# Value projections moved between the mixing products, and four smaller reorderings, in a two-layer attention and mixture-of-experts kernel

### Which function is being tuned?

```python
x = x + tanh(g_xattn[0]) * _L0_xattn_ref(_layernorm(x), ctx_768, ...)   # 16 heads of 16
x = x + tanh(g_ffn[0])   * _L0_ffn_ref(_layernorm(x), ...)              # 8 experts, top 2, expm rotations
x = x + tanh(g_xattn[1]) * _L1_xattn_ref(_layernorm(x), ctx_768, ...)   # 16 heads of 64, LoRA, 4 IPA tokens
x = x + tanh(g_ffn[1])   * _L1_ffn_ref(_layernorm(x), ...)              # shared expert + 8 experts, top 2

# in _L0_ffn_ref, behind the experts
for i in range(NROT):                      # NROT = 3
    moe_out = moe_out @ expm(gens[i])
gate = sigmoid(concat([abel_out, moe_out]) @ gc_w + gc_b)
return residual + abel_out * (1.0 - gate) + moe_out * gate

# in _L1_xattn_ref
q_in = x @ Wq + _lora(x, ...)
k_in = org_ctx @ Wk + _lora(org_ctx, ...)
v_in = org_ctx @ Wv + _lora(org_ctx, ...)  # does not depend on x
out = _attention(q_in, k_in, v_in) + IPA_SCALE * _attention(q_in, ipa_ctx @ Wk_ipa, ipa_ctx @ Wv_ipa)
return out @ Wo + bo + _lora(out, ...)
```

### Which lines change?

Five things change places; no arithmetic is added or taken away.

1. The six value units of batch 0 of layer 1 leave the prologue. On PE each follows one of the mixing products 1 to 6; its two read-outs follow on ACT and DVE in the same stage. The value weights (part 2) are loaded first, ahead of the IPA weights and the other parts.
2. In the layer-1 attention the ten units from the second query on are placed one half-step earlier.
3. The transposition of the expert bias (PE) goes in front of the last of the eight "abel" products, and on DVE the first scaling of the generators goes ahead of the bias copies.
4. On DVE the low cut of the first gathered tile goes ahead of the rest of the exponentials' setup and of the scaled identities.
5. In layer 0 GpSimd adds the output bias to X behind the query masks of batch 1, not ahead of those of batch 0, and the bias is loaded behind three more chunks of context and weights.

```diff
         else:
-            at = dict(enumerate((0, 2, 3, 4, 5, 6, 7, 8, 9, 10, 11, 12, 13, 13, 14, 15, 15)))
+            at = dict(enumerate((0, 1, 2, 3, 4, 5, 6, 7, 8, 9, 10, 12, 13, 13, 14, 15, 15)))
             out_at = {0: 5, 1: 9, 2: 11}
...
         def merged_sync(sp, parts, done):
-            if parts[0] == 1:
+            if parts[0] == 2:
...
         def prologue_units(L):
-            ahead = L.k_units if L.index else []
-            rest = L.q_units + L.v_units + L.i_units if L.index else L.front
+            ahead = L.v_units + L.k_units if L.index else []
             found, done = [], 0
-            for n, u in enumerate(ahead + rest):
+            for n, u in enumerate(ahead + [u for u in L.front if u not in ahead]):
...
             for _, kind, u, n, ns, _ in prologue_units(L):
-                if l and u == L.v_units[0]:
-                    pe.wait_ge(s["routed_in"][0], 16 * len(HOMES0) * E + 32)
                 unit(kind, u, n, ns, 0, 0)
...
-                out_bias_gpsimd(pool, 0)
                 masks(0, 0)
                 for b in range(B):
                     for n in range(pieces_by(b), pieces_by(b + 1)):
                         if b + 1 < B and n == pieces_by(b) + 2:
                             masks(b + 1, b + 1)
+                            if b == 0:
+                                out_bias_gpsimd(pool, 0)
...
-        FIRST_K = len(L1.k_units)
-        ahead_units = L1.k_units
+        FIRST_V, FIRST_K = len(L1.v_units), len(L1.v_units) + len(L1.k_units)
+        ahead_units = L1.v_units + L1.k_units
...
             if n == 0:
+                pe.wait_ge(s["routed_in"][0], 16 * len(HOMES0) * E + 32)
                 pe.wait_ge(s["below_set"], 2)
+            if n == FIRST_V:
                 pe.wait_ge(s["e_in"], 32 + 32)
...
                 if b == 5:
                     table_tensor(pe, 0)
+                if b == B - 1:
+                    bias_turn_tensor(pe)
...
         def tiles0_vector(dve):
-            cut_x0_vector(dve, 0)
             for i in range(NT + 1):
...
                 mm.then_inc(s["f_mm_0"], 1)
+                if 1 <= b <= FIRST_V:
+                    ahead_tensor(pe, b - 1)
...
                 if b >= 1:
                     gate(b - 1)
+                if 2 <= b:
+                    ahead_vector(dve, b - 2)
             gate(B - 1)
...
             chunks_sync(sp, 2, NE)
+            sp.wait_ge(s["chunk_lo"], 1)
+            chunks_sync(sp, NE, NE + 3)
             for l in range(2):
                 o = ROW[f"bo{l}"][0]
                 sp.dma_start(out_bias[:, l, :], ...).then_inc(s["w1_in"], 16)
-            sp.wait_ge(s["chunk_lo"], 1)
-            chunks_sync(sp, NE, NE + 3)
...
+            merged_sync(sp, (2,), s["routed_in"][0])
             own_sync(sp)
             merged_sync(sp, (1,), s["e_in"])
             merged_sync(sp, (0, 3), s["w1_in"])
-            merged_sync(sp, (2,), s["routed_in"][0])
...
             turn_scalar(act, 2)
+            for n in range(FIRST_V):
+                ahead_scalar(act, n)
             mix_scalar(act)
             ipa_scalar(act)
-            for n in range(3):
+            for n in range(FIRST_V, FIRST_V + 3):
                 ahead_scalar(act, n)
...
+            expm_first_vector(dve)
             bias_vector(dve)
-            expm_first_vector(dve)
+            cut_x0_vector(dve, 0)
             expm_rest_vector(dve)
             eyes_vector(dve)
             tiles0_vector(dve)
```

More of the change, by code:

```diff
@@ L785, in front_done @@
             if isinstance(bs, int) and bs == 0:
-                ahead = len(L.k_units)
-                return last if L.index == 0 else {"q": ahead + len(L.q_units), "k": ahead + len(L.q_units),
-                                                  "v": ahead + len(L.q_units) + len(L.v_units), "i": len(L.front)}[which]
+                ahead = len(L.v_units) + len(L.k_units)
+                return last if L.index == 0 else {"v": len(L.v_units), "q": ahead + len(L.q_units),
+                                                  "k": ahead + len(L.q_units), "i": len(L.front)}[which]
             if bs == 1 and isinstance(bv, int):
@@ L1867, in rows_gpsimd, with bias_turn_tensor, bias_tensor @@
                     scatter(i - 2)
-        def bias_tensor(pe):
+        def bias_turn_tensor(pe):
             pe.transpose(pb[0][0:E * NM, 0:128], b1[:, :, :].rearrange("p e m -> p (e m)"), identf[:, :])\
               .then_inc(s["bias_mm"], 1)
+        def bias_tensor(pe):
             pe.wait_ge(s["bias_set"], 1)
@@ L2545, in _ @@
             turn_scalar(act, 2)
+            for n in range(FIRST_V):
+                ahead_scalar(act, n)
             mix_scalar(act)
             ipa_scalar(act)
-            for n in range(3):
+            for n in range(FIRST_V, FIRST_V + 3):
                 ahead_scalar(act, n)
             norm_scalar(act, 3)
-            for n in range(3, FIRST_K):
+            for n in range(FIRST_V + 3, FIRST_K):
                 ahead_scalar(act, n)
@@ L2593, in _ @@
             dve.wait_ge(s["ffn"], FFN0)
-            norm_vector(dve, 3, X, Y, (0, 3))
+            norm_vector(dve, 3, X, Y, (FIRST_V, FIRST_V + 3))
             ipa_vector(dve)
-            for n in range(3, FIRST_K):
+            for n in range(FIRST_V + 3, FIRST_K):
                 ahead_vector(dve, n)
@@ L2628, in _ @@
             ipa_tensor(pe)
-            for n in range(FIRST_K):
+            for n in range(FIRST_V, FIRST_K):
                 ahead_tensor(pe, n)
```

### Where does the old version spend its time?

How to read it: one execution, slowest core, us unless ns; L and a number is a source line. 1 busy time by engine, 2 the same in 40 slices (tenths; PEclk the granted TensorE clock), 3 DMA queues, 4 the chain that set the end, 5 groups by cost and what they waited for, 6 DMA issues and landing times.

```text
span 983.5 us, 21996 instructions
## 1 busy us (share of the span) xinstructions
PE 861.8 (88%) x7463; PEld 682.4 (69%) x7463; DVE 668.6 (68%) x1532; ACT 497.5 (51%) x1058; POOL 500.8 (51%) x525
## 2 busy tenths in 40 slices
PE   1789999999897999977679899898998976999994
PEld 1579988888775877755456677676776766666663
DVE  6487766666875768776657677777787777743333
ACT  4365555555533645542356655656556553334441
POOL 4779999998512324211126745556455562124420
PEclk9899999999856999998799999999999998999997
DMA  5423333347382225447002222222221248911114
GB/s 174 158 87 95 107 113 107 116 149 240 124 293 78 65 81 156 136 124 262 29 23 87 66 66 87 66 86 74 76 86 63 66 139 270 351 39 55 59 45 129
DMA packets 81485, 113.73 MB, mean 116 GB/s; under 512 B 7786, under 2 KB 60083, under 8 KB 81284
## 3 DMA queue, kind: packets, MB, share of 16 engines
q1 hardware_dynamic: 75556, 99.92, 32.0%
q0 software_dynamic: 4032, 11.02, 3.7%
q10 hardware_dynamic: 1824, 1.84, 0.5%
HBM read 75.78 MB, written 36.96 MB: 115 GB/s over the span
## 4 chain that ended last, share of the span: by engine, by line
PE 51%; DVE 15%; POOL 13%; issue 8%; ACT 6%; DMA 6%; SPq 0%; ACTq 0%; DVEq 0%; POOLq 0%
PE sp L892 5%; PE tp L906 5%; PE pb L850 5%; POOL Z L1296 4%; PE sp L2053 4%; PE tp L2053 3%; POOL Z L1304 3%; PE pb L2083 3%; POOL qz L1373 3%; PE tp L2278 3%; PE pb L871 3%; PE pb L844 3%; PE sp L1909 2%; ACT ST L1041 2%; PE pb L1927 2%
## 5 line engine op out<-in xcount | busy, mean ns | idle before, releaser
L1048 ACT ACTIVATE ST<-tp 125x672 f32<-125x672 f32 (+1 forms) x128 | 93.4, 730 | 156.3 <-PE tp L906 156.3
L892 PE MATMUL sp<-KT,qz 128*112 128x375 f16 (+1 forms) x768 | 118.5, 333 | 32.7 <-ACT ST L1041 21.2
L1296 POOL TENSOR_SCALAR Z<-Z 128x512 f32<-128x512 f32 x94 | 140.9, 1499 | 4.4 <-DMA Z<-in_moe 4.2
L906 PEld LDWEIGHTS tp<-identf,ST 112*125 112x125 f32 x768 | 98.5, 191 | 24.2 <-issue 14.3
L906 PE MATMUL tp<-identf,ST 112*125 112x112 f32 x768 | 111.6, 282 | 4.3 <-POOL ST L1404 3.3
L1304 POOL TENSOR_TENSOR Z<-Z 128x512 f16<-128x512 f32 x94 | 111.0, 1181 | 6.2
L892 PEld LDWEIGHTS sp<-KT,qz 128*112 128x112 f16 (+1 forms) x768 | 66.9, 129 | 63.7 <-ACT ST L1041 29.5
L1857 POOL DMA_INDIRECT back<-ST,slot_row x42 | 43.6, 1039 | 127.8 <-ACT ST L1967 67.1
L1851 POOL DMA_INDIRECT ST<-rows,slot_from x42 | 41.5, 988 | 93.6 <-DVE slot_weight L1836 52.7
L1177 DVE TENSOR_SCALAR_CACHE_REDUCE ST<-sp 112x375 f32<-112x375 f32 x128 | 65.0, 545 | 35.2 <-PE sp L892 35.1
L1404 POOL TENSOR_TENSOR ST<-pn,sums 112x8 f32<-112x8 f32 x64 | 12.9, 201 | 142.6 <-ACT ST L1041 142.6
(11 more groups left out here) (352 smaller groups left out, 1993.1 us busy)
## 6 DMA issues: line engine op xcount, KB each, us to landing
Z<-in_moe SPq DMA_DIRECT2D x86, 256.0 KB, 3.1
cut_scratch<-Z SPq DMA_DIRECT2D x86, 256.0 KB, 2.6
KT<-cut_scratch SPq DMA_DIRECT2D x16, 384.0 KB, 7.8
W<-cut_scratch SPq DMA_DIRECT2D x8, 512.0 KB, 5.6
W<-cut_scratch SPq DMA_DIRECT2D x32, 128.0 KB
W<-w_scratch SPq DMA_DIRECT2D x6, 512.0 KB, 8.8
V<-cut_scratch SPq DMA_DIRECT2D x8, 384.0 KB
own_scratch<-Z SPq DMA_DIRECT2D x8, 256.0 KB, 3.6
```

The source lines that it names most:

```text
L892: mm = pe.matmul(SB_[j][0:S, 0:L.keys], q, kT[bs % 2][qb][r, t, 0:L.keys], start=(n == 0), stop=(n == 2))
L906: mm = pe.transpose(TB_[j][0:CHUNK, c * S:(c + 1) * S], P_[:, st % 2, j, c * CHUNK:(c + 1) * CHUNK], identf[0:S, 0:S])
L1048: act.activation(PT[:, st % 2, :, 0, :] if l else PT0[:, st % 2, :, :], TP2[0:CHUNK, :, 0:NCH * S], ACT.Copy)\
L1296: pool.tensor_scalar(whole, whole, WS, None, ALU.mult).then_inc(s["cut_up"], 1)
```

### How fast was the old version?

| what | value |
|---|---|
| time, median of 3 runs | 988.82 us |
| profiled execution: its own time, its span | 985.29 us, 983.5 us |
| PE busy / DVE / ACT / POOL | 88% / 68% / 51% / 51% |
| mean granted TensorE clock | 0.945 |
| chain that ended last: PE / DVE / POOL / issue | 51% / 15% / 13% / 8% |
| attention of layer 1, 568.54 to 771.48 us (five batches): PE busy | 189.85 of 202.94 us |
| mixing, 453.70 to 461.20 us: PE busy, granted clock | 7.50 of 7.50 us, 0.70 |
| norm between mixing and queries, 461.20 to 480.00 us: PE busy | 12.57 of 18.80 us |
| prologue of layer 1, 480.00 to 500.00 us: PE busy, granted clock | 16.20 of 20.00 us, 0.78 |

### What was expected?

TensorE was taken as nearly the limit in layer-1 attention, busy 189.85 of 202.94 us over five batches. Terms: 5.5 + 4 - 0.5 = 9 us off, giving 980 us, 0.9% faster; range 968 to 990.

### Faster or slower?

Faster: a run takes 1.1% less time than it did.

The kernel after takes 981.3 us, the median of 20 runs (967.12 to 993.7); before it takes 988.51 us, the median of 20 (978.87 to 996.02). The ratio of the times is 0.9888, with a 95% interval from 0.9863 to 0.9913: by this ratio the kernel after is 11 us faster. The ratio on record takes fast runs alone and is not the quotient of the two medians, which are 7.2 us or 0.7% apart. The forecast was 980 us and 0.9% faster.

The account below looks back on a forecast made before the run.

Parts of the forecast that it names:

- the term of the sum that was mis-sized: Layer-1 attention: units placed one half-step earlier save 0.8 us for each of seven batches, 5.5 us off.
- The mechanism behind that term: Layer-1 attention: second query unit fills most of the scores' wait of up to 1.5 us; part of the idle returns later.
- The start of the routed stage: Start of the routed stage: PE's first expert product waits for the first tile's low cut; placed earlier, about 4 us off.
- The value units: Layer-1 prologue and mixing: 6.5 us leave the path before the IPA unit, 6.6 us come back on the PE-bound mixing.
- The clock item: Behind the queries of layer 1: with less work there the clock may rise later, 0 to 1 us lost.
- the slower alternative: Mixing: value weights land after the second product, clock stays half through the units, 8 us more, 992 us; slower 0.03.
- The bias sum: Layer 0: it moves into GpSimd's 5 us wait for the third masks, so it costs nothing.

### Why was the prediction right?

The sum came out right: 0.9% or 9 us faster was forecast; the ratio is 0.9888, 1.1% faster, and the medians of 20 runs are 7.2 us apart. Its parts did not all come out right, and that they met so near is in part luck. The attention gave about 4 us more than forecast. The traces show 14.6 us less from the end of layer 0 to the last scatter, and the timed runs 7 to 11 us in all, so that 4 to 7 us are lost somewhere in a typical run, for which the forecast had no term.

The main cause is the placement in the attention of layer 1. With only the ten units placed one half-step earlier the kernel took 980.85 us against 987.92, and the stretch from the first scores to the last IPA unit 260.2 us in place of 269.9; the kernel after has the same 260.2. A steady batch takes 39.45 us in place of 40.59. The forecast had 0.8 us for each of seven batches and 5.5 in all. A steady batch gave 1.13. The IPA unit itself stands one half-step earlier, so that about 0.6 of the 9.7 us is a shift of the mark and no time saved: from the first scores of the first batch to those of the eighth it took 276.1 us in place of 285.2, 9.1 less. Five steady batches are 5.7 of these; the other 3.4 lie in the first two batches, 78.8 us in place of 82.2, which the term sized as ordinary ones. This is the term of the sum that was mis-sized.

The mechanism behind that term was right only in part. The prediction said that the second query unit, put into the empty half-step, fills PE's wait for the exponentials, and that part of the idle comes back later. It does fill it (1.38 us before, 0.20 after), but the first pair of heads takes 4.75 us either way, and its scores still wait for the exponentials at the end, which set it; filling a wait that something else bounds shortens nothing at that place. What the move gives is elsewhere. With the query unit moved alone a batch takes 39.87 us: its read-outs on ScalarE and VectorE are done one pair earlier, and the third pair loses the 0.70 us in which the output transposition waited for VectorE's key read-out (5.00 to 4.38 us). With the keys and the IPA unit moved alone a batch takes 40.67 us, since the query unit and two keys now crowd one pair (4.56 to 6.06 us) and eat the gain of the sixth pair, which loses a key unit (7.19 to 6.39 us). Only both together give 1.13 us: 0.62 in the third pair and 0.79 in the sixth, less 0.28 in the second. Keys moved without the query gain nothing (988.49 us against 987.84), and the query without the keys gains two thirds of the attention's time in the trace; the timed runs, 980.3 us against 987.84 with an interval of the ratio of 0.9923 to 1.0002, do not tell it from nothing or from the whole.

The start of the routed stage was forecast at 4 us and gave 4.2. The row of the low cut behind the generator scalings and the identities said where the path lay, and with this order changed alone the first gather and the first expert product stand 7.5 us apart in place of 12.0; the kernel took 984.32 us against 987.92, ratio 0.9944.

The value units were forecast to give back about what they take: 6.6 us on the mixing against 6.5 off the prologue, and up to 1 us for the clock. After the change the mixing's start and the norm's first statistics are 19.1 us apart in place of 13.0, the first query product and the IPA unit 6.5 in place of 13.6, and the IPA unit with the start of the scores takes 1.4 us more. With the units moved alone the time was 989.36 us against 987.92, interval of the ratio 0.9983 to 1.0048. The move of matmuls from one PE-bound place on the path to another is a wash. The clock item is seen as well: between 502.6 and 510 us the granted clock was 0.54, where it had been 1.00 behind the start of the same unit before, and the IPA unit took 3.12 us in place of 1.77. The condition of the slower alternative that was named, 992 us with value weights that land late, did not come about: PE went from the second mixing product to the first value unit without a wait.

The bias sum was said to cost nothing since it fits into GpSimd's idle of 5 us ahead of the third masks. That step failed: it looked at GpSimd only. The sum of 4.51 us holds VectorE: a cut of one row by 784 elements took 5.01 us beside it in place of 0.95, and ended 0.8 us behind it. In its old place the sum held a cut too (2.46 us beside it, 0.69 without, and the first query masks begin 1.7 us earlier). With this part alone moved the kernel took 991.73 us against 987.92, ratio 1.0025 with an interval of 0.9986 to 1.0064, so a cost is not shown, and one of over 0.7% is excluded; the mean granted clock of its ten runs, 0.9395 for 0.9439, leans to one of 3 to 4 us, an estimate, though with only the value units moved it was low as well, 0.9384. The 11 us by which layer 0 is longer in the profile after are no measure of it: over the profiles of all eight kernels layer 0 ended between 272.5 and 284.9 us, the earliest at a granted clock of 0.96 and 0.94 between 40 and 100 us, the latest at 0.80 and 0.77, and the latest of all was a kernel that left the sum in place. The profile before happened to be the earliest of them. Whether the held cut makes the fall of the clock in layer 0 more frequent, and whether that is what is missing from the 14.6 us, stays open; it would take many profiles of either kernel.

The Trainium skill, "SBUF — State Buffer", section "Who interferes with whom", says that a VectorE instruction with two SBUF inputs contends with a GpSimd instruction that reads SBUF, and that the one that comes second is blocked for the whole of the other. This case's trace agrees: the cut of 0.95 us that began 0.33 us behind the sum ended 0.83 us after the sum's end, and in the kernel with only the sum moved a cut that takes 0.40 us elsewhere ended 0.27 us after it.

### What carries over to other kernels?

In a pipeline in which one engine is near its limit, price a moved unit by the interval from one anchor (here the scores) to the next, not by the idle in front of it: a filled wait gives nothing where another engine sets the interval, and the gain lies where the unit is taken out of a full interval, or where its read-outs leave before something else needs that engine. Moves that belong together have to be tried together, since one alone can lose what the pair gains. Matmuls moved ahead of a point where the path waits for the same engine only change places, and a long GpSimd sum is priced at what VectorE does beside it too.

### What did the runs show of the hardware?

A low granted clock can outlast the idle in front of it by far, with PE busy all the time. In the kernel with only the bias sum moved PE idled for 2 of 4 us between 56 and 60 us, and then (window, us, busy times of PE, PEld, DVE, ACT, POOL, clock, DMA):

```profile
56.00:60.00 4.00, 2.04 (x8) 1.47 (x8) 3.93 (x9) 2.45 (x3) 3.85 (x3) 0.66 0.01 4
...
64.00:68.00 4.00, 4.00 (x20) 3.70 (x19) 2.16 (x7) 1.31 (x3) 3.76 (x5) 0.50 0.34 99
...
84.00:88.00 4.00, 4.00 (x33) 3.51 (x32) 2.11 (x7) 2.41 (x5) 3.85 (x4) 0.93 0.03 13
```

For 24 us, in each of the six windows from 60 to 84 us, PE was busy without a gap at 0.50, which is 1.2 GHz, and came back to the upper level only then.

The same gap can also end in either level. The kernel before and the one with only the value units moved run the same order in layer 0, and from 54 to 64 us PE is busy alike in both. Rows of PE, first of the kernel before:

```profile
64.10 1.17 PE L892 MATMUL sp<-KT,qz 128*112 128x375 f16 x6 [1.73 <-DVE ST L1181]
...
65.75 1.26 PE L923 MATMUL pb<-V,ST 125*112 125x17 f32 x12
```

```profile
64.11 1.62 PE L891 MATMUL sp<-KT,qz 128*112 128x375 f16 x6 [1.74 <-DVE ST L1178]
...
66.75 2.29 PE L922 MATMUL pb<-V,ST 125*112 125x17 f32 x12
```

Behind an idle of 1.73 us the clock stayed at 1.00 in the one; behind 1.74 us it was 0.50 from 66 to 78 us in the other. What decides between the two these traces don't show. In the six profiles with a clock of 0.91 or less between 40 and 100 us layer 0 ended 4 to 12 us later than in the two with 0.94 and 0.96, which is as much as the whole change is worth.
